# The last row tile's residual added on TensorE, and two orders of work changed, in a graph-attention layer on eight cores

## The edit

Three things are changed. At A, the last contraction step goes tile by tile: each of the four tiles gets its three passes before the next, where before the four high-by-high passes came first. In group 0, VectorE splits the second block of R22 and forms the second block of T4 ahead of the sum P1 + P6, not behind it. For the last row tile of the mix, x is split into a high and a low part, which go through an identity matrix into the tile's PSUM bank as its first two passes; the statistics and the normalisation then read PSUM, and the addition on VectorE is left out for that tile. GpSimd makes the identity at the start, ScalarE casts it to fp32r, and the parts of x lie in the space of the split x, which has been read by then.

```diff
@@ semaphores left out @@
+        diagonal = sb("diagonal", [P, P], F32)
+        identity = sb("identity", [P, P], F32R)
...
+        x_hi, x_lo = xt_hi[:, 0, 0:D], xt_lo[:, 0, 0:D]
...
             q_w, k_w = 2 * KT - 2, 2 * KT - 1
+
+            def last_hi_hi(t):
+                pe.matmul(a_ps[t], wqk_hi[:, q_w, tile(t)], wqk_hi[:, k_w, :], start=False, stop=False)
+
             pe.wait_ge(wqk_hi_done, 2 * KT - 1)
+            last_hi_hi(0)
             for t in range(KT):
-                pe.matmul(a_ps[t], wqk_hi[:, q_w, tile(t)], wqk_hi[:, k_w, :], start=False, stop=False)
-            pe.wait_ge(wqk_split, 2 * KT)
-            for t in range(KT):
+                if t == 0:
+                    pe.wait_ge(wqk_split, 2 * KT - 1)
                 pe.matmul(a_ps[t], wqk_hi[:, q_w, tile(t)], wqk_lo[:, k_w, :], start=False, stop=False)
+                if t + 1 < KT:
+                    last_hi_hi(t + 1)
+                if t == 0:
+                    pe.wait_ge(wqk_split, 2 * KT)
                 pe.matmul(a_ps[t], wqk_lo[:, q_w, tile(t)], wqk_hi[:, k_w, :], start=False,
                           stop=True).then_inc(a_done, 1)
 
@@ -411,12 +429,19 @@
                 if n >= MIX:
 
                     pe.wait_ge(summed, n - MIX + 1)
+                if n == MT - 1:
+
+                    pe.wait_ge(identity_made, 1)
+                    pe.wait_ge(x_hi_done, 1)
+                    pe.matmul(mix_ps[n], identity[:, :], x_hi, start=True, stop=False)
+                    pe.wait_ge(x_split, 1)
+                    pe.matmul(mix_ps[n], identity[:, :], x_lo, start=False, stop=False)
                 for m in range(MT):
                     if n == 0:
 
                         pe.wait_ge(v_split, m + 1)
                     mm = passes(mix_ps[n], (p_hi[:, n % 2, m, :], p_lo[:, n % 2, m, :]),
-                                (v_hi[:, m, :], v_lo[:, m, :]), m == 0, m == MT - 1)
+                                (v_hi[:, m, :], v_lo[:, m, :]), m == 0 and n < MT - 1, m == MT - 1)
                 mm.then_inc(mixed, 1)
 
         @block.scalar
@@ -580,6 +605,14 @@
             for m in range(PAIRS - 1, MT):
                 split_v(m)
             for n in range(1, MT):
+                if n == 3:
+                    act.wait_ge(diagonal_cut, 1)
+                    nc.scalar.copy(identity[:, :], diagonal[:, :]).then_inc(identity_made, 1)
+                if n == MT - 1:
+
+                    act.wait_ge(v_done, MT)
+                    act.wait_ge(rows_loaded[n % XS], DMA * (MT // XS))
+                    nc.scalar.copy(x_hi, rows[:, n % XS, :]).then_inc(x_hi_done, 1)
                 split_p(n)
 
         @block.vector
@@ -722,12 +755,16 @@
 
                 r = rows[:, n % XS, :]
 
-                dve.wait_ge(mixed, n + 1)
-                dve.wait_ge(rows_loaded[n % XS], DMA * (n // XS + 1))
-                nc.vector.tensor_tensor(r, mix_ps[n], r, ALU.add).then_inc(summed, 1)
-
-                dve.wait_ge(summed, n + 1)
-                nc.vector.bn_stats(stats[:, n, :], r).then_inc(stats_done, 1)
+                if n < MT - 1:
+                    dve.wait_ge(mixed, n + 1)
+                    dve.wait_ge(rows_loaded[n % XS], DMA * (n // XS + 1))
+                    nc.vector.tensor_tensor(r, mix_ps[n], r, ALU.add).then_inc(summed, 1)
+
+                    dve.wait_ge(summed, n + 1)
+                    nc.vector.bn_stats(stats[:, n, :], r).then_inc(stats_done, 1)
+                else:
+                    dve.wait_ge(mixed, n + 1)
+                    nc.vector.bn_stats(stats[:, n, :], mix_ps[n]).then_inc(stats_done, 1)
 
                 dve.wait_ge(stats_done, n + 1)
                 nc.vector.bn_aggr(moments[:, n, :], stats[:, n, :]).then_inc(moments_done, 1)
@@ -791,10 +828,10 @@
             form_t(T3, 1)
             split_b(T2, 1)
             split_b(T3, 1)
+            split_b(R22, 1)
+            form_t(T4, 1)
 
             form_p1_p6(0)
-            form_t(T4, 1)
-            split_b(R22, 1)
             split_b(T4, 1)
 
 
@@ -833,6 +870,10 @@
                 split_v(m)
             split_p(1)
             for n in range(MT):
+                if n + 2 == MT - 1:
+                    dve.wait_ge(x_hi_done, 1)
+                    nc.vector.tensor_tensor(x_lo, rows[:, (MT - 1) % XS, :], x_hi.bitcast(F32),
+                                            ALU.subtract).then_inc(x_split, 1)
                 if n + 2 < MT:
                     split_p(n + 2)
                 finish(n)
@@ -844,7 +885,7 @@
                                     ALU.add).then_inc(last_var_eps_done, 1)
 
             dve.wait_ge(rstd_done, MT)
-            nc.vector.tensor_scalar(rows[:, n % XS, :], rows[:, n % XS, :], moments[:, n, 0:1], rstd[:, n:n + 1],
+            nc.vector.tensor_scalar(rows[:, n % XS, :], mix_ps[n], moments[:, n, 0:1], rstd[:, n:n + 1],
                                     ALU.subtract, ALU.mult).then_inc(last_normed, 1)
 
         @block.gpsimd
@@ -856,6 +897,10 @@
             nc.gpsimd.memset(zeros[:, :], 0.0).then_inc(warm_ready, 1)
             nc.gpsimd.memset(eps[:, :], EPS).then_inc(constants, 1)
             nc.gpsimd.memset(minus_half[:, :], -0.5).then_inc(constants, 1)
+            nc.gpsimd.memset(diagonal[:, :], 1.0).then_inc(ones_set, 1)
+            pool.wait_ge(ones_set, 1)
+            nc.gpsimd.affine_select(diagonal[:, :], diagonal[:, :], pattern=[[-1, P]], compare_op=ALU.is_equal,
+                                    fill=0.0, base=0, channel_multiplier=1).then_inc(diagonal_cut, 1)
             pool.wait_ge(constants, 2)
 
             for i in range(PAIRS):
```

More of the change, by code:

```diff
@@ L158, in graph_attention_layernorm @@
         p_split = sem("p_split")
+        ones_set = sem("ones_set")
+        diagonal_cut = sem("diagonal_cut")
+        identity_made = sem("identity_made")
+        x_hi_done = sem("x_hi_done")
+        x_split = sem("x_split")
         mixed = sem("mixed")
```

## The computation

```python
output = jnp.einsum('bni,io->bno', feature, weight)
q = jnp.einsum('bni,io->bno', feature, wq)
k = jnp.einsum('bni,io->bno', feature, wk)
alpha = jnp.einsum('bno,bmo->bnm', q, k)
alpha = jnp.maximum(alpha, 0.0) * (graph != 0).astype(alpha.dtype)
alpha = jax.nn.softmax(alpha, axis=1)
return jnp.einsum('bnm,bmo->bno', alpha, output)
# and around it
x = _layernorm(x + _L0_gnn_ref(x, adj, ...), axis=-1)
```

## The kernel as it stood

| | before |
|---|---|
| time of the profiled execution | 154.68 us |
| its span, slowest core | 153.1 us |
| cores | 152.6 to 153.1 us, granted TensorE clock 0.975 to 0.982 |
| TensorE busy | 144.9 us (95%) |
| VectorE / ScalarE / GpSimd busy | 97.7 / 59.6 / 18.6 us |
| chain of waits that ended last | TensorE 92%, VectorE 2%, issue 2%, GpSimd 1% |
| last matmul of A (L308) starts, one matmul per | 19.02 us, 0.26 us |
| last matmul of the mix (L263) starts | 146.77 us |
| statistics, moments, variance, 1/deviation, final normalisation of tile 7 | 0.69, 0.18, 0.15, 0.55, 0.55 us |
| last load of x rows (L252): issued, issue to landing | 134.51 us, 2.5 to 3.1 us (median 2.7) |
| cast of the last column of probabilities (L505) | 136.37 us, 1.05 us, after 4.39 us idle |

### Profiler output for the unedited kernel

How to read it: one execution, slowest core, us unless ns; L and a number is a source line. 1 busy time by engine, 2 the same in 40 slices (tenths; PEclk the granted TensorE clock), 3 DMA queues, 4 the chain that set the end, 5 groups by cost and what they waited for, 6 DMA issues and landing times.

```text
span 153.1 us, 2170 instructions; the slowest of 8 cores (152.6 to 153.1 us)
## 1 busy us (share of the span) xinstructions
PE 144.9 (95%) x664; PEld 119.7 (78%) x664; DVE 97.7 (64%) x158; ACT 59.6 (39%) x97; POOL 18.6 (12%) x40
## 2 busy tenths in 40 slices
PE   6999999999999999899999999999999999999940
PEld 6988878888888886688888888888888888888820
DVE  0455499999336868767977779996157337436441
ACT  3344497697244552063151637664202220220000
POOL 1000000000000003030030300000022440441511
PEclk9999889999999999999999999999999999999996
DMA  2999980017000000052360532900001431421111
GB/s 88 237 248 232 278 271 21 4 24 250 4 0 0 0 0 0 16 154 110 86 188 0 152 122 58 220 0 2 0 0 73 118 87 71 137 71 68 68 68 68
DMA packets 6443, 13.77 MB, mean 90 GB/s; under 512 B 672, under 2 KB 928, under 8 KB 6432
## 3 DMA queue, kind: packets, MB, share of 16 engines
q1 hardware_dynamic: 6288, 13.50, 30.5%
q10 hardware_dynamic: 144, 0.13, 0.3%
HBM read 11.53 MB, written 2.10 MB: 89 GB/s over the span
## 4 chain that ended last, share of the span: by engine, by line
PE 92%; DVE 2%; issue 2%; POOL 1%; POOLq 0%; ACT 0%; DVEq 0%; ACTq 0%
PE ps L261 27%; PE ps L263 27%; PE ps L262 27%; PE ps L278 4%; PE ps L297 2%; PE ps L289 2%; PE ps L293 2%; POOL probs L866 1%; PE ps L308 1%; PE ps L307 1%; PE ps L304 1%; DVE stats L730 0%; DVE xt_raw L727 0%; DVE probs L675 0%; DVE probs L652 0%
## 5 line engine op out<-in xcount | busy, mean ns | idle before, releaser
L262 PE MATMUL ps<-b_lo,b_hi 128*128 128x512 f32 x64 | 24.9, 389 | 0.0
L263 PE MATMUL ps<-b_hi,b_lo 128*128 128x512 f32 x64 | 24.9, 389 | 0.0
L261 PE MATMUL ps<-b_hi 128*128 128x512 f32 x64 | 24.9, 389 | 0.0
L700 DVE TENSOR_TENSOR b_lo<-probs,b_hi 128x1024 fp32r<-128x1024 f32 x8 | 9.9, 1236 | 16.8 <-ACT b_hi L505 16.8
L505 ACT CAST b_hi<-probs 128x1024 fp32r<-128x1024 f32 x8 | 8.4, 1049 | 25.8 <-PE ps L263 25.8
L866 POOL TENSOR_TENSOR probs<-xt_raw,probs 128x512 f32<-128x512 f32 x4 | 5.2, 1299 | 81.5 <-ACT probs L478 81.5
L261 PEld LDWEIGHTS ps<-b_hi 128*128 128x128 f32 x64 | 12.0, 188 | 2.5
L262 PEld LDWEIGHTS ps<-b_lo,b_hi 128*128 128x128 f32 x64 | 12.0, 188 | 2.5
L263 PEld LDWEIGHTS ps<-b_hi,b_lo 128*128 128x128 f32 x64 | 12.0, 188 | 2.4
L261 PE MATMUL ps<-xt_hi,a_hi 128*128 128x512 f32 x32 | 12.8, 401 | 0.2 <-issue 0.2
L261 PE MATMUL ps<-b_hi,s_hi 128*128 128x512 f32 x32 | 12.7, 396 | 0.2 <-DVE b_lo L661 0.2
(11 more groups left out here) (83 smaller groups left out, 257.0 us busy)
## 6 DMA issues: line engine op xcount, KB each, us to landing
xt_raw<-adj_t SPq DMA_DIRECT2D x8, 512.0 KB, 3.7
xt_raw<-x_t SPq DMA_DIRECT2D x8, 256.0 KB, 12.0
xt_raw<-x SPq DMA_DIRECT2D x8, 256.0 KB, 3.2
out<-xt_raw SPq DMA_DIRECT2D x8, 256.0 KB, 2.0
probs<-wk_t SPq DMA_DIRECT2D x4, 256.0 KB, 5.7
probs<-w SPq DMA_DIRECT2D x1, 1024.0 KB, 13.7
probs<-wq_t SPq DMA_DIRECT2D x3, 256.0 KB, 7.3
probs<-wq_t ACTq DMA_DIRECT2D x1, 128.0 KB, 4.2
```

What stands on the lines that cost most here:

```text
L261: pe.matmul(dst, left[0], right[0], start=first, stop=False, skip_group_check=onto)
L262: pe.matmul(dst, left[0], right[1], start=False, stop=False, skip_group_check=onto)
L263: return pe.matmul(dst, left[1], right[0], start=False, stop=last, skip_group_check=onto)
L700: nc.vector.tensor_tensor(p_lo[:, n % 2, :, :], probs[:, :, tile(n)], p_hi[:, n % 2, :, :].bitcast(F32), ALU.subtract).then_inc(p_split, 1)
```

## Timing with the edit

Faster: a run takes 1.2% less time than it did.

The changed kernel takes 153.77 us (median of 11 runs, 153.35 to 154.16), the kernel before, run beside it again, 155.54 us (median of 10 runs, 155.16 to 156.87). The ratio is 0.9876, with a 95% interval of 0.9853 to 0.9899: 1.9 us less (1.6 to 2.3, the ratio's distance from 1 times 155.54). The profiled execution of the kernel after took 153.35 us, with a span of 151.8 us on its slowest core (the cores: 150.1 to 151.8 us, granted TensorE clock 0.971 to 0.987). Among the 39 executions behind the experiments with T4's block formed first and with group 0's order undone, three took 173 to 174 us, at a lower clock on a part of the cores, and are left out of those two ratios.

The account below looks back on a forecast made before the run. TensorE was taken to bound the kernel, busy 144.9 us of the 153.1 us span. Gains of 0.3 us at A, 1.0 in group 0 and 0.2 at the end summed to 1.5 us: 153.8 us, range 153.2 to 154.9.

Parts of the forecast that it names:

- group 0's order of work on VectorE: Group 0: TensorE's two waits, 1.1 us, nearly vanish; the P1+P6 sum may come 0.1 us later; net gain 1.0 us.
- T3's product: Group 0: the third product may come 0.1 us later, along with the P1+P6 sum.
- The step that missed: Group 0: ScalarE copies P5 about 1.1 us earlier, GpSimd's sum ends before the third product, and both waits nearly vanish.
- At A: End of A: the last step finishes tile by tile, so the first two tiles are ready earlier; 0.3 us saved.
- The end: Kernel's end: addition saves 0.79 us, two identity matmuls cost 0.46 us, normalisation perhaps 0.1 us slower; net gain 0.2 us.
- the final normalisation from PSUM: Kernel's end: the last normalisation, 0.55 us before, reads PSUM and is perhaps 0.1 us slower.
- The rival: Tile 7: the row load ahead of its casts overruns about 0.9 us slack by 2 us; about 155.8 us; no separate chance.

## Looking back

### Why the prediction was right, and where a step of it missed

The forecast was 153.8 us (153.2 to 154.9), from a sum of 1.5 us saved (155.24 less 1.5 is 153.74, which rounds to 153.7); measured were 153.77 us, 1.9 us (1.6 to 2.3) below the kernel before. By the stretches of the traces the sum is 1.6 us.

**The main cause is group 0's order of work on VectorE**: the split of R22's second block and the forming of T4's second block ahead of the sum P1 + P6. T3, R22 and T4 are the last three of the group's seven block products on TensorE; P1, P5 and P6 are the results of the first three. TensorE's two waits there, for R22 and for T4, came to 1.17 us (5.39 us from T3's first matmul to group 1's first before, 4.22 after) out of 1.6. With that order alone changed in the kernel before, the cores at full clock needed 4.21 us; and with that order undone in the changed kernel the stretch was 5.38 us again and the time came back to within the measurement's error of the kernel before (ratio 0.9989, 0.9969 to 1.0009). The prediction had this term at 1.0 us: 1.1 for the waits, less 0.1 for T3's product, which would come later and in the traces came 0.03 us later (T3's first matmul 0.25 us behind the one before it on core 0 before, 0.28 on core 5 after).

**The step that missed: why T4's wait goes.** The prediction said that with T4's second block formed early, ScalarE copies P5 1.1 us earlier, GpSimd's sum P1 + P5 ends before the third product (T3's) is complete, and so both waits nearly vanish. In the changed kernel P5's copy and the sum do come early (the copy began 0.86 us behind T3's first matmul before and 0.49 us ahead of it after) and both waits are gone, but for T4's wait the early sum alone would not have been enough. The trace of before bears the first cause: C22, VectorE's addition for which T4's product waits, began 0.10 us behind the end of GpSimd's sum. But what stood ahead of C22 in VectorE's queue had ended only 0.2 us before that sum (its mask at 61.16 us, the sum at 61.38), so taking the sum out of the way could bring C22 forward by little. The run that only moved P5's copy ahead on ScalarE showed it, on cores at full clock: the sum was ready 2.9 us before C22 began, C22 itself came 0.3 us earlier, and T4 still started 2.15 to 2.19 us behind R22, 2.14 in the kernel before; only R22's wait (0.3 us) was gone. How far behind T3's first matmul C22 began, with what stood last in front of it, on one core at full clock of each kernel:

| kernel | C22 behind T3's first matmul | T4 behind R22 | what stood last |
|---|---|---|---|
| before (core 0) | 3.00 us | 2.14 us | GpSimd's sum |
| P5's copy first (core 1) | 2.71 us | 2.19 us | VectorE's queue |
| T4's block formed first, R22's split behind (core 3) | 2.32 us | 1.80 us | VectorE's queue |
| both ahead: the kernel after (core 5) | 1.80 us | 1.38 us | TensorE's product |

In the second row R22 itself starts 0.3 us earlier, so C22's 0.3 us only keep up with it. The same edit of VectorE's order empties the queue ahead of C22: that is why one edit removed two causes. T4's block moved ahead alone was not enough: the kernel took 153.10 us against 153.74, and 0.66 of the 1.17 us were gone. (R22's split moved alone was not run.) That the term came out at the right size although one of its two causes had not been seen is luck: the edit happened to serve both.

**At A**, the product of the two weights, whose last step now finishes tile by tile, 0.3 us were forecast, and it was 0.34: Q's first matmul came 0.60 to 0.61 us behind A's last before and 0.26 to 0.27 after, on all eight cores, at the lowered clock that both executions had in that stretch. The reason given, the low part of A's first tile ready too late, holds there: on core 5 it now ends 0.17 us before A's last matmul begins. At full clock a part of the wait stays. In the changed kernel with only group 0's order undone the distance was 0.33 to 0.51 us where the old order at A gave 0.78 and the bare pace is 0.23; the median is again 0.34 us less.

**The end** was forecast to give 0.2 us and gave 0.1. The addition with its gap went (0.79 us), and 0.08 us more that had not been counted, as the statistics started 0.49 us behind the last matmul, the addition 0.57. Two more matmuls cost 0.51 us, not 0.46. The mis-sized term is the final normalisation from PSUM: 0.26 us slower (0.81 against 0.55 us), where 0.1 had been allowed, while the statistics cost the same from either memory (0.70 and 0.69 us). The trace shows one kind of instruction losing time by its source and the other not. The Trainium skill's VectorE: DVE Perf Modes, under Why PSUM operands drop a tier, says why such an instruction might: two elements per cycle of one fp32 tensor need both read ports of SBUF, and PSUM has one. The measured durations agree with it. The errors of the terms were of opposite sign, group 0 too small by 0.2 us and the end too large by 0.1, and this too brought the sum near.

**The rival** forecast, tile 7 held up by the load of its x rows (155.8 us), did not come about: ScalarE did wait for the load, but it landed in time for the cast at 136.0 us, 2.7 us after its issue, and tile 7's operands were ready 1.4 us ahead of TensorE; 0.9 us had been estimated.

What stays open is 0.3 us between the 1.6 us of the stretches and the 1.9 us of the times. It is inside the interval of the ratio; the two profiled executions themselves were 1.3 us apart (154.68 and 153.35 us). The stretches that were not priced (the start, and Q's stage) spread by over 1 us among the cores, so no run here can say whether the 0.3 us are more than scatter.

### What to carry to other kernels

A wait names the one thing that ended it. Before pricing its removal, look up when the next candidates would have ended it: here VectorE's own queue ended only 0.2 us before GpSimd's sum, and moving P5's copy alone, which cured only the named cause, was worth 0.3 us at full clock where the two waits were 1.2. The answer depends on the pace: on cores at 0.82 of the clock, where TensorE's passes are longer, the same edit took 0.35 of 0.55 us off T4's wait. Where the instruction that another engine waits for (C22) is late, list what its engine does between its inputs and it, and move those that have slack to an earlier place. Moving an addition to TensorE by an identity only pays for the difference: here 0.87 us were saved, and 0.51 us of matmuls on the engine that was the bottleneck and 0.26 us of a slower last step were paid.

### What the runs showed of the hardware

VectorE's final normalisation (a tensor_scalar of 128 x 512 float32) took 0.545 to 0.549 us from SBUF and 0.808 to 0.812 us from PSUM, on every core and at either clock of TensorE; the statistics took 0.69 and 0.70 us.

The granted clock of TensorE came in three patterns for the same program. In the executions of before and after it fell, to a mean of 0.81 to 0.87 of the full 2.4 GHz between 14 and 24 us, when VectorE, ScalarE and the DMA queues were busy too, and went back to 1.00 by 30 us; that mean lies between the levels of 1.2 and 2.4. Windows of the kernel before, core 0 (us, busy time of each engine, granted clock, DMA share, GB/s):

```profile
14.00:24.00 10.00, 9.83 (x39) 7.88 (x38) 6.69 (x11) 6.89 (x13) 0.00 (x0) 0.83 0.86 259
110.00:140.00 30.00, 30.00 (x134) 24.84 (x134) 15.96 (x23) 5.47 (x6) 8.87 (x20) 1.00 0.26 80
```

In a comparison in which every kernel took about 173 us it stayed at 0.81 on some cores of every kernel, while others of the same program ran at 1.00. Cores 0 and 3 of the kernel before with group 0's order alone changed, in one execution:

```profile
14.00:24.00 10.00, 9.82 (x38) 7.84 (x38) 6.40 (x11) 6.97 (x14) 0.00 (x0) 0.81 0.88 257
110.00:140.00 30.00, 30.00 (x115) 24.97 (x115) 13.23 (x19) 6.31 (x8) 5.13 (x12) 0.81 0.11 36
```

```profile
14.00:24.00 10.00, 9.61 (x43) 7.67 (x42) 7.07 (x12) 6.78 (x14) 0.00 (x0) 1.00 0.81 249
110.00:140.00 30.00, 30.00 (x134) 24.85 (x133) 14.76 (x23) 5.24 (x5) 9.95 (x24) 1.00 0.23 80
```

Between 110 and 140 us both cores are busy for all 30 us, but core 0 gets through 115 matmuls and core 3 through 134. Between 14 and 24 us core 3 has much the same load on VectorE, ScalarE and DMA as core 0, at 1.00, so this load by itself doesn't explain the lower clock. In the third pattern, in the profiled executions of two more kernels, all cores had a mean of 0.987 or more. The Trainium skill's TensorE: Matmul & The Clock Gate, under Seeing it yourself, tells of a limiter that takes a die to 13/16 of the clock once three of its cores run dense matmuls, and holds it while the load lasts. The level agrees with the 0.81 measured. That it holds while the load lasts does not agree with the executions of before and after, where on all eight cores TensorE was busy for 109 us or more of the 110 us from 30 to 140 us, at 1.00; nor does the whole die agree with the execution above, where cores 0 and 1 had a mean of 0.82 and cores 2 and 3 of the same die 0.99. The measurements decide: times from different comparisons can't be set against one another.
